# Two attentions on Trainium2: first maxima over 32 rows, stacks in batches, last step's scores over 128 rows, and a causal attention whose norm and projections are one block

## The chip, the cores and the metric

The kernel runs on all 8 cores of one Trainium2 chip. Two cores work on each of the 4 batches. Every core computes the first attention and the local layers for all 1024 positions of its batch (nothing is exchanged between cores), and from the second attention on only half of the query tiles: its own 512 positions. Its last output is the residual of those. The time is the device time of the slowest core, in microseconds (us).

The engines of a core are named as in the profile: PE is TensorE (matrix products), PEld its weight loads, DVE is VectorE, ACT is ScalarE, POOL is GpSimd, SP is SyncE, which here issues the DMAs. A q marks an engine's queue (SPq).

## What is computed

```python
x = x + L0_attn(layernorm(x))     # 16 heads of 8, RMS-normed q and k, softmax over all 1024 keys
x = x + L0_ffn(layernorm(x))      # 6 local layers: windowed attention (16 heads of 64), gated MLP
x = x + L1_attn(layernorm(x))     # causal, latent, one shared k and v head
x = x + L1_ffn(layernorm(x))      # gated MLP, inputs and weights quantised to FP4

def L0_attn(x):                   # x (4, 1024, 128) float32
    q, k, v = split(x @ Wqkv.T + bqkv, 3)
    q, k = rmsnorm(heads(q)) * wq, rmsnorm(heads(k)) * wk
    return softmax(q @ k.T) @ heads(v) @ Wo.T + bo

def L1_attn(x):
    latent = x @ Wc_down                                   # 128 -> 64
    q = heads(latent @ Wq_up)                              # 64 -> 16 heads of 8
    k, v = split(latent @ Wkv_up, 2)                       # 64 -> one k and one v of 8
    return softmax(causal(q @ k.T / sqrt(8))) @ v @ Wc_proj
```

## The kernel before

Activations lie with features on the 128 partitions and tokens along the free dimension. `XR` (128 x 1024) is the residual of the batch, `XQ` (128 x 512) that of the core's own query tiles. `build` calls five stages one after the other: `full_attention`, `local_transformer`, `multi_query_attention`, `fp4_mlp`, `store_residual`. Each is a block of one program per engine, with semaphores between them; a stage starts on an engine when all engines have left the one before.

Both attentions are made by `attend`, which is given a `source` that makes q, k and v: `head_projection` for the first, `latent_projection` for the second. The second has a block of its own in front, `layer_norm_all` with the tag `pl_ln`, which writes the normed `pl_XN`.

**The norms.** A layer norm is: mean by a matmul with `ones_mean`, centred by DVE, squared by ACT, variance by narrow matmuls of one column, `pow` by POOL, and the inverse deviation spread to all partitions by matmuls with the identity (L150 in the head, L173 for the inverse RMS norms of q and k, and in `layer_norm_all`). DVE multiplies. An fp32 matmul is recorded as two instructions.

**Stacks.** Heads go in groups of four (`NGRP` = 4 groups, `GRP` = 4 heads in a group); head j of a group lies on partitions 32j to 32j+31, with 8 dimensions used. `stack(i)` copies 32 rows of q or k as a high and a low part (L437, L438, a `select` matmul each, both into one PSUM bank) so that each head's 32 rows hold what a product in fp32r needs; ACT moves the bank to `QS` or `KS` (L574). For the first attention there are 8 stacks of k (2 halves of the keys by 4 groups) and 8 of q; `stacks_for[0]`, the first three, are what step 0 needs. `QX` is a copy of four heads' queries with zeros in the other heads' rows, so that a matmul over all 128 rows gives one head's scores. SP writes it from `QS` by DMA (`place_queries`, L391).

**Maxima.** For each step n (a block of 512 queries and a group of heads: 8 steps in the first attention, 4 in the second) the largest score of each query must be known. `maximum_scores` (L451) multiplies `QX` with `KS` over 128 rows into one of three PSUM banks `pM`; DVE reduces it (L661), 32 times a step in the first attention and 24 in the second, half of those behind a matmul that adds the causal mask; then one reduction gives `neg_max` (L665). `turn` transposes it, DVE copies it to `shift`, POOL splits it into two parts, and SP writes both into spare rows of `QS` by two DMAs (`place_shift`, L381), so that the step's scores come out with the maximum already taken off.

**Steps.** `step(n)` makes 8 units: scores of 128 keys by 512 queries for each of four heads (L533, 32-row matmuls in pairs on different rows of the array), a mask matmul in the causal one, exponentials by ACT (L586), and the product with the values (`mix`, L523). At the end of a step ACT copies the sums (`z_sb`, L588). In the causal attention a unit has only the columns from `first_col` on.

The order on PE and DVE is written out in `aside`: maxima, turns, inversions, normalisations and projections have a due place, and `run_aside(until)` emits what is due. All 32 maxima of step 0 and some 11 of step 1 stand before step 0 (`START = NM + LATER + 10`), with the remaining stacks strewn among them, one after every two maxima; later maxima run beside the steps.

While the first attention starts, DVE also quantises the last MLP's weights (the `guest`, tiles named `fw`). In `local_layers` the MLP works on chunks of 256 tokens; the residual of all six layers is kept in `XA` and added to `XR` at the end, by two DVE instructions over all 1024 tokens (L1774).

## Time and profile before

| what | us |
|---|---|
| median of 3 timed runs | 1461.35 (1460.71 to 1462.37) |
| the profiled execution, its own time | 1469.78 |
| its span, first to last instruction, on its slowest core (core 1) | 1468.0 |
| spans of its 8 cores | 1465.8, 1468.0, 1453.6, 1459.0, 1455.7, 1456.0, 1452.2, 1459.2 |

The trace is that of core 1. The profile shows of each engine when it was busy and what ended its idle time. PEclk is TensorE's granted clock as a share of 2.4 GHz: 1.00 is full speed, 0.50 is 1.2 GHz; on the page it is given in tenths by slice, 9 standing for 90% or more. A timeline row groups the instructions of one line that follow one another.

| stage, first attention to end (core 1) | from, us | to, us |
|---|---|---|
| head: norm, projections, first stacks | 0 | 42.72 |
| maxima ahead of step 0 | 42.72 | 83.40 |
| steps of the first attention | 83.40 | 287.97 |
| its end, norm of the local layers, six local layers | 287.97 | 1236.19 |
| norm, projections, stacks of the second attention | 1237.93 | 1277.22 |
| its maxima and steps | 1277.22 | 1397.93 |
| its end, the MLP in FP4, the store | 1397.93 | 1468.0 |

### The profile page before, as it was taken

How to read it: one execution, taken by the hardware profiler on the slowest of the kernel's cores; microseconds unless marked ns; L12 is line 12 of the kernel's file. 1: busy time of each engine (PE TensorE's matmuls, PEld its weight loads, DVE VectorE, ACT ScalarE, POOL GpSimd, SP SyncE). 2: the span in 40 equal slices, each digit the busy share in tenths (PEclk: the TensorE clock that was granted, in tenths of full speed). 3: DMA queues.
4: the chain of work that ended last, by engine and by line, in shares of the span. 5: the costliest groups of instructions: out<-in, count | busy, mean ns of one | idle time of the engine just before them, and what ended most of it. 6: DMA issues, size and time to landing. Idle time of an engine off the chain costs nothing. (4 is left out here: it accounts for less than half of the span.)

```text
span 1468.0 us, 32413 instructions; the slowest of 8 cores (1452.2 to 1468.0 us)
## 1 busy us (share of the span) xinstructions
PE 1338.2 (91%) x12275; PEld 891.6 (61%) x12275; DVE 1135.0 (77%) x1827; ACT 927.3 (63%) x1600; POOL 881.7 (60%) x457
## 2 busy tenths in 40 slices
PE   7899999867999999999999999999999996699954
PEld 6333333245777777777777777777777774344332
DVE  3577788169999999999999999999999962276135
ACT  3246556636777778777777777778777761224412
POOL 3034240069998899889988998899888830100011
PEclk8568899978999999999999999999999996589755
DMA  2000000062454445544544454445444330100000
GB/s 58 15 9 16 9 17 2 2 163 72 107 124 99 102 102 124 99 101 99 128 98 99 98 131 98 96 101 131 92 88 88 87 73 0 40 9 9 2 1 7
DMA packets 229273, 102.61 MB, mean 70 GB/s; under 512 B 210960, under 2 KB 213840, under 8 KB 228992
## 3 DMA queue, kind: packets, MB, share of 16 engines
q1 hardware_dynamic: 228928, 99.96, 30.2%
q8 instruction: 99, 1.62, 0.5%
q0 software_dynamic: 192, 0.59, 0.1%
q14 instruction: 54, 0.44, 0.1%
HBM read 71.41 MB, written 25.56 MB: 66 GB/s over the span
## 5 line engine op out<-in xcount | busy, mean ns | idle before, releaser
L1538 POOL TENSOR_TENSOR lt_rn<-lt_ssg,lt_mhalf 128x16 f32<-128x16 f32 x96 | 278.1, 2902 | 35.9 <-DVE lt_ssg L1638 33.3
L661 DVE TENSOR_REDUCE att_row_max<-att_pM 128x1 f32<-128x512 f32 (+1 forms) x352 | 214.8, 659 | 85.0 <-PE att_pM L451 57.2
L1546 POOL TENSOR_TENSOR lw_rot_c<-lw_qn,lt_tab_g 128x1024 f32<-128x1024 f32 x96 | 266.2, 2773 | 0.0
L586 ACT ACTIVATE att_PT<-att_pS 128x1024 f32<-128x1024 f32 (+3 forms) x192 | 166.9, 916 | 108.9 <-PE att_pS L533 62.9
L1656 DVE TENSOR_TENSOR lt_rot_s<-lw_qn,lt_tab_g 128x512 f32<-128x512 f32 x192 | 194.5, 1053 | 3.6
L606 POOL CAST att_shift_parts<-att_shift 16x128 fp32r<-16x128 f32 x12 | 3.4, 279 | 294.6 <-DVE att_shift L671 294.6
L451 PE MATMUL att_pM<-att_KS,att_QX 128*128 128x512 f32 (+1 forms) x352 | 157.4, 523 | 14.0 <-DMA att_QX<-att_QS 5.1
L1645 DVE TENSOR_TENSOR lw_qn<-lt_raw,lt_rn 128x1024 f32<-128x1024 f32 x96 | 155.1, 1616 | 0.7 <-POOL lt_rn L1538 0.5
L1203 PE MATMUL lt_pP<-lw_w_hi,lt_x_hi 128*128 128x512 f32 x288 | 146.9, 510 | 8.5 <-DVE lw_w_lo L1603 4.1
L1562 POOL TENSOR_TENSOR lt_rot_s<-lt_rot_s,lw_rot_c 128x1024 f32<-128x1024 f32 x48 | 140.4, 2926 | 7.4 <-DVE lt_rot_s L1656 0.6
L1630 DVE TENSOR_REDUCE lt_ss<-lt_sq 128x8 f32<-128x512 f32 x192 | 128.2, 668 | 10.5 <-ACT lt_sq L1395 9.0
L451 PEld LDWEIGHTS att_pM<-att_KS,att_QX 128*128 128x128 f32 x352 | 68.7, 220 | 106.4 <-DVE att_row_max L661 75.8
L1393 ACT ACTIVATE lt_raw<-lt_pP 128x512 f32<-128x512 f32 x192 | 116.4, 606 | 11.4 <-PE lt_pP L1205 5.3
L1395 ACT ACTIVATE lt_sq<-lt_pP 128x512 f32<-128x512 f32 x192 | 117.7, 613 | 5.4 <-DVE lt_ss L1630 5.4
L1416 ACT ACTIVATE lt_z_t<-lt_pT 128x512 f32<-128x512 f32 x96 | 53.9, 596 | 99.8 <-PE lt_pT L1210 98.7
L1445 ACT ACTIVATE lw_k_t<-lt_pT 64x512 f32<-64x512 f32 x192 | 113.7, 592 | 4.2 <-PE lt_pT L1210 1.7
L1205 PE MATMUL lt_pP<-lw_w_hi,lt_x_lo 128*128 128x512 f32 x288 | 115.0, 399 | 0.0
L1204 PE MATMUL lt_pP<-lw_w_lo,lt_x_hi 128*128 128x512 f32 x288 | 114.6, 398 | 0.0
L1210 PE MATMUL lt_pT<-ident,lt_rot_s 128*128 128x128 f32 x768 | 101.8, 276 | 9.0 <-ACT lt_q_t L1416 4.3
L1262 PE MATMUL lt_pZ<-lw_v_blk,lt_ex_t 128*32 128x128 f32 x3072 | 103.8, 275 | 3.9 <-DVE lt_z_n L1693 1.6
L523 PE MATMUL att_pZ<-att_PT,att_VS 128*32 128x512 f32 (+3 forms) x768 | 105.7, 627 | 1.2 <-ACT att_PT L586 1.2
L1210 PEld LDWEIGHTS lt_pT<-ident,lt_rot_s 128*128 128x128 f32 x768 | 89.0, 142 | 28.4 <-issue 14.1
(282 smaller groups left out, 2716.6 us busy)
## 6 DMA issues: line engine op xcount, KB each, us to landing
lw_v_blk<-lt_v SPq DMA_DIRECT2D x384, 128.0 KB, 4.3
lt_v<-lt_v_sb SPq DMA_DIRECT2D x48, 512.0 KB, 4.9
lw_stage<-l_wqkv SPq DMA_DIRECT2D x30, 256.0 KB, 3.2
att_QX<-att_QS SPq DMA_DIRECT2D x48, 64.0 KB, 2.0
lw_w_o<-l_wo SPq DMA_DIRECT2D x6, 512.0 KB, 5.4
lw_w<-l_w SPq DMA_DIRECT2D x6, 341.0 KB, 5.2
lw_w<-l_w SPq DMA_DIRECT2D x6, 192.0 KB, 5.8
lw_qn<-l_wqkv SPq DMA_DIRECT2D x4, 256.0 KB, 4.1
```

The lines of the kernel that those rows point to most:

```text
L451: mm = pe.matmul(bank[:, 0:width], QX[:, n % 2, j, qt * P:(qt + 1) * P], KS[:, kg, kh * CH:kh * CH + width], start=True, stop=not diagonal)
L586: act.activation(PT[:, (2 * i + h) % 4, :, c0:CH], pS[h][:, :, c0:CH], ACT.Exp).then_inc(exps, 1)
L661: dve.tensor_reduce(row_max[:, j * QSLOT + qt, kh:kh + 1], bank[:, 0:width], AX.X, ALU.max).then_inc(slot_read, 1)
L1203: pe.matmul(pP[c % 2][:, :], x_hi[n % 2][:, :], w_hi[b][:, cols], start=True, stop=False)
L1210: mm = pe.transpose(pT[bank][:, k * P:(k + 1) * P], src(k), ident[:, :])
L1395: act.activation(sq[:, c % 2], pP[c % 2][:, :], ACT.Square).then_inc(proj_read, 1)
L1538: pool.tensor_tensor(rn[:, side], ssg[:, side], mhalf[:, :].to_broadcast([P, LH]), ALU.pow).then_inc(rn_ready, 1)
L1546: pool.tensor_tensor(rot_c[:, side], qn[:, side], bcast_mid(tab_g[:, 0, side, :], LH), ALU.mult).then_inc(rot_c_ready, 1)
L1562: pool.tensor_tensor(rot_s[:, 0], rot_s[:, 0], rot_c[:, 0], ALU.add).then_inc(rot_q_ready, 1)
L1630: dve.tensor_reduce(ss[:, side, 8 * half:8 * half + 8], sq[:, half].rearrange("p (h n) -> p h n", n=LD), AX.X, ALU.add).then_inc(ss_done, 1)
L1645: dve.tensor_tensor(qn[:, side], raw[:, side], bcast_last(rn[:, side], LD), ALU.mult).then_inc(qn_ready, 1)
L1656: mm = dve.tensor_tensor(rot_s[:, side, :, 32 * h:32 * h + 32], qn[:, side, :, 32 - 32 * h:64 - 32 * h], bcast_mid(tb, LH), ALU.mult)
```

## The change

1. The matmuls with the identity that spread the inverse deviations, in `head_projection` and in `layer_norm_all` (called for the local layers and for the last MLP), become transposes.
2. In step 0 of both attentions the maxima are taken from `QS` and `KS` over the 32 rows of a head, not from `QX`. `place_queries(0)` goes; `QX` serves from step 1 on.
3. The stacks are grouped in `batches`: three single ones, then in the first attention two of three stacks of k, one of three of q and one of four of q, in the second one of three of q; in a batch all high parts come before all low parts, and they go to up to four banks. They stand behind 6, 12 and 18 maxima of step 0, the fourth behind all 32.
4. In the last step of both attentions the scores are made over 128 rows from `QX` and the whole `KS`. Its shift is written to `QX` by eight DMAs of one row each in place of two into `QS`.
5. The last addition `XR` + `XA` is made by chunks of 256 tokens, behind each chunk of the last layer's MLP.
6. `pl_ln` goes. `latent_projection` folds the centring matrix `center` and the latent weights into one matrix `folded` (128 x 144), projects `XR` itself, and scales q, k and v by the inverse deviations. `center` and `own` are loaded at the start of the kernel, the masks of the causal attention are made by DVE with the select matrices, and the values are scaled and written by DVE in place of ACT.

```diff
+        sp.dma_start(center[:, :], d["c_center"]).then_inc(later_loaded, 16)
+        sp.dma_start(own[:, :], d["own_tiles"]).then_inc(later_loaded, 16)
...
-                mm = pe.matmul(pA[u][:, t * P:(t + 1) * P], rs[:, u, t:t + 1].to_broadcast([P, P]), ident[:, :], start=True, stop=True)
+                mm = pe.transpose(pA[u][:, t * P:(t + 1) * P], rs[:, u, t:t + 1].to_broadcast([P, P]), ident[:, :])
...
-                    mm = pe.matmul(dst[:, t * P:(t + 1) * P], rinv_wide[:, u, s, t], ident[:, :], start=True, stop=True)
+                    mm = pe.transpose(dst[:, t * P:(t + 1) * P], rinv_wide[:, u, s, t], ident[:, :])
...
-    stacks = []
-    for qb in range(QBLK):
-        for g in range(NGRP):
-            if g < KG and qb == 0:
-                stacks += [(1, u, g) for u in range(KHALVES)]
-            stacks.append((0, qb, g))
+    batches = [[(1, u, 0)] for u in range(KHALVES)] + [[(0, 0, 0)]]
+    batches += [[(1, u, g) for g in range(1, KG)] for u in range(KHALVES) if KG > 1]
+    batches += [[(0, qb, g) for g in range(1 if qb == 0 else 0, NGRP)] for qb in range(QBLK)]
+    FIRST = KHALVES + 1
+    stacks = [s for batch in batches for s in batch]
     stacks_for = [max(i for i, s in enumerate(stacks) if s in ((0, qb, g), (1, KHALVES - 1, min(g, KG - 1)))) + 1 for qb, g in steps]
...
+            if causal:
+                dve.wait_ge(w_loaded, 48)
+                dve.tensor_copy(mask[:, :, :], mask_f[:, :, :]).then_inc(masks_set, 1)
+                dve.tensor_copy(ident_b[:, :], ident[:, :]).then_inc(masks_set, 1)
+                dve.wait_ge(rows_set, 1)
...
                 for a in range(2):
-                    sp.dma_start(QS[3 * HD + a:P:32, qb, g].bitcast(F32).rearrange("j (t q) -> j t q", q=P),
-                                 shift_parts[:, a, :].bitcast(F32)).then_inc(shift_placed[n % 2], 16)
+                    if n < NS_ - 1:
+                        sp.dma_start(QS[3 * HD + a:P:32, qb, g].bitcast(F32).rearrange("j (t q) -> j t q", q=P),
+                                     shift_parts[:, a, :].bitcast(F32)).then_inc(shift_placed[n % 2], 16)
+                        continue
+                    for j in range(GRP):
+                        row = 32 * j + 3 * HD + a
+                        sp.dma_start(QX[row:row + 1, n % 2, j].bitcast(F32).rearrange("o (t q) -> o t q", q=P),
+                                     shift_parts[j * QSLOT:(j + 1) * QSLOT, a, :].bitcast(F32)).then_inc(shift_placed[n % 2], 16)
...
-                if n >= 2:
+                if n >= 3:
...
-            place_queries(0)
...
-            def stack(i):
-                side, u, g = stacks[i]
+            def stack(batch):
+                side, u, _ = batch[0]
                 high, low, ready, count = src["parts"](side, u)
-                rows = slice(0, HD) if side and causal else slice(32 * g, 32 * g + 32)
-                bank = pS[i // 2 % 2][:, i % 2]
+                first = stacks.index(batch[0])
                 pe.wait_ge(ready, count)
-                pe.wait_ge(stack_read, max(i - 3, 0))
-                pe.matmul(bank, select[rows, 2 * side], high[rows], start=True, stop=False)
-                pe.matmul(bank, select[rows, 2 * side + 1], low[rows], start=False, stop=True).then_inc(stacked, 1)
+                pe.wait_ge(stack_read, max(first + len(batch) - 4, 0))
+                for part, half in ((high, 0), (low, 1)):
+                    for i, (_, _, g) in enumerate(batch, first):
+                        rows = slice(0, HD) if side and causal else slice(32 * g, 32 * g + 32)
+                        mm = pe.matmul(pS[i // 2 % 2][:, i % 2], select[rows, 2 * side + half], part[rows],
+                                       start=half == 0, stop=half == 1)
+                        if half:
+                            mm.then_inc(stacked, 1)
...
-                    pe.wait_ge(qx_placed[n % 2], 16 * GRP * (n // 2 + 1))
+                if n and i == 0:
+                    pe.wait_ge(qx_placed[n % 2], 16 * GRP * (n // 2 + n % 2))
                 pe.wait_ge(slot_read, max(at - SLOT_BANKS + 1, 0))
-                mm = pe.matmul(bank[:, 0:width], QX[:, n % 2, j, qt * P:(qt + 1) * P],
-                               KS[:, kg, kh * CH:kh * CH + width], start=True, stop=not diagonal)
+                q_rows = QX[:, n % 2, j] if n else QS[rows_of(j), qb, g]
+                k_rows = KS[:, kg] if n else KS[rows_of(j), kg]
+                mm = pe.matmul(bank[:, 0:width], q_rows[:, qt * P:(qt + 1) * P], k_rows[:, kh * CH:kh * CH + width],
+                               start=True, stop=not diagonal)
                 if diagonal:
                     mm = pe.matmul(bank[:, width - 2 * P:width], ident_b[:, :], mask[:, 1], start=False, stop=True)
...
-                pe.wait_ge(shift_placed[n % 2], 32 * (n // 2 + 1))
+                last = n == NS_ - 1
+                pe.wait_ge(shift_placed[n % 2], 32 * (n // 2 + 1) + (96 if last else 0))
...
-                            mm = pe.matmul(pS[h][:, k, c0:CH], KS[rows_of(j), kg, i * P:(i + 1) * P],
-                                           QS[rows_of(j), qb, g, c0:CH], start=True, stop=not causal)
+                            q_rows = QX[:, n % 2, j] if last else QS[rows_of(j), qb, g]
+                            k_rows = KS[:, kg] if last else KS[rows_of(j), kg]
+                            mm = pe.matmul(pS[h][:, k, c0:CH], k_rows[:, i * P:(i + 1) * P], q_rows[:, c0:CH],
+                                           start=True, stop=not causal)
...
-            for i in range(stacks_for[0]):
-                stack(i)
+            for batch in batches[:FIRST]:
+                stack(batch)
             if causal:
                 pe.wait_ge(masks_set, 2)
-            for i in range(stacks_for[0], len(stacks)):
-                run_aside(2 * (i - stacks_for[0] + 1))
-                stack(i)
+            for k, batch in enumerate(batches[FIRST:]):
+                run_aside(6 * (k + 1) if k < 3 else NM)
+                stack(batch)
...
+    def tensor(pe):
+        for u in range(2):
+            pe.matmul(pC[u][:, :], center[:, :], XR[:, cols(u)], start=True, stop=True).then_inc(centred, 1)
+        pe.wait_ge(loaded, 32)
+        pe.matmul(pW[0][:, 0:FOLD], down_t[:, :], up[:, :], start=True, stop=True).then_inc(through_ps, 1)
+        for u in range(2):
+            pe.wait_ge(sq_ready, u + 1)
+            for t in range(CH // P):
+                k = u * CH // P + t
+                mm = pe.matmul(pVar[u][:, k:k + 1], sq[:, u, t * P:(t + 1) * P], ones_mean[:, 0:1], start=True, stop=True)
+            mm.then_inc(var_ready, 1)
+        pe.wait_ge(through_ready, 1)
+        pe.matmul(pW[1][:, 0:FOLD], center[:, :], through[:, :], start=True, stop=True).then_inc(folded_ps, 1)
+        pe.wait_ge(folded_ready, 1)
+        for u in range(2):
+            pe.matmul(pK[u][0:HD, :], folded[:, P:P + HD], XR[:, cols(u)], start=True, stop=True).then_inc(k_ps, 1)
+        pe.wait_ge(own_ready, 1)
+        pe.matmul(pQ, folded[:, 0:P], XQ[:, :], start=True, stop=True).then_inc(q_ps, 1)
+        for u in range(2):
+            pe.wait_ge(rs_ready, u + 1)
+            for t in range(CH // P):
+                k = u * CH // P + t
+                mm = pe.transpose(pRK[u][0:HD, t * P:(t + 1) * P], rs[:, k:k + 1].to_broadcast([P, HD]), ident[:, :])
+            mm.then_inc(k_spread, 1)
+        pe.wait_ge(rs_own_ready, 1)
+        for t in range(OWN // P):
+            mm = pe.transpose(pRQ[:, t * P:(t + 1) * P], rs_own[:, t:t + 1].to_broadcast([P, P]), ident[:, :])
+        mm.then_inc(q_spread, 1)
+        for t in range(QT):
+            mm = pe.matmul(pV[:, t * HD:(t + 1) * HD], XR[:, t * P:(t + 1) * P], folded[:, P + HD:FOLD], start=True, stop=True)
+        mm.then_inc(v_ps, 1)
...
+        dve.tensor_scalar(by_tiles(part[:, :]), tiles_of(XR, 0), own[:, 0:1], None, ALU.mult).then_inc(own_ready, 1)
+        dve.wait_ge(own_ready, 1)
+        dve.scalar_tensor_tensor(out=by_tiles(XQ[:, :]), in0=tiles_of(XR, 1), scalar=own[:, 1:2], in1=by_tiles(part[:, :]),
                                  op0=ALU.mult, op1=ALU.add).then_inc(own_ready, 1)
...
+        dve.wait_ge(own_ready, 2)
+        dve.wait_ge(through_ps, 1)
+        dve.tensor_copy(through[:, :], pW[0][:, 0:FOLD]).then_inc(through_ready, 1)
+        for u in range(2):
+            dve.wait_ge(var_ready, u + 1)
+            dve.tensor_scalar(ve[:, half_tiles(u)], pVar[u][:, half_tiles(u)], LN_EPS, None, ALU.add).then_inc(ve_ready, 1)
         lead["vector"](dve)
+        dve.wait_ge(rs_ready, 2)
+        dve.tensor_scalar(rs_part[:, :], of_parity(rs, 0), own[:, 0:1], None, ALU.mult).then_inc(rs_parted, 1)
+        dve.wait_ge(rs_parted, 1)
+        dve.scalar_tensor_tensor(out=rs_own[:, :], in0=of_parity(rs, 1), scalar=own[:, 1:2], in1=rs_part[:, :],
+                                 op0=ALU.mult, op1=ALU.add).then_inc(rs_own_ready, 1)
+        for u in range(2):
+            dve.wait_ge(k_raw_ready, u + 1)
+            dve.wait_ge(k_spread, u + 1)
+            dve.tensor_tensor(kn[:, cols(u)], k_raw[:, cols(u)], pRK[u][0:HD, :], ALU.mult).then_inc(k_ready, 1)
+        dve.wait_ge(q_raw_ready, 1)
+        dve.wait_ge(q_spread, 1)
+        dve.tensor_tensor(qn[:, :], q_raw[:, :], pRQ[:, :], ALU.mult).then_inc(q_ready, 1)
         for u in range(2):
             dve.wait_ge(k_hi_ready, u + 1)
             dve.tensor_tensor(k_low[:, cols(u)], kn[:, cols(u)], k_high[:, cols(u)], ALU.subtract).then_inc(k_lo_ready, 1)
         dve.wait_ge(q_hi_ready, 1)
         dve.tensor_tensor(q_low[:, :], qn[:, :], q_high[:, :], ALU.subtract).then_inc(q_lo_ready, 1)
...
     def scalar(act):
         for u in range(2):
-            act.wait_ge(lat_ps, u + 1)
-            act.activation(lat[:, cols(u)], pL[u + 1][0:LAT, :], ACT.Copy).then_inc(lat_ready, 1)
-        act.wait_ge(lat_ps, 3)
-        act.activation(lat_own[:, :], pL[0][0:LAT, :], ACT.Copy).then_inc(lat_ready, 1)
+            act.wait_ge(centred, u + 1)
+            act.activation(sq[:, u], pC[u][:, :], ACT.Square).then_inc(sq_ready, 1)
+        act.wait_ge(folded_ps, 1)
+        act.activation(folded[:, :], pW[1][:, 0:FOLD], ACT.Copy).then_inc(folded_ready, 1)
         for u in range(2):
             act.wait_ge(k_ps, u + 1)
-            act.activation(kn[:, cols(u)], pK[u][0:HD, :], ACT.Copy).then_inc(k_ready, 1)
+            act.activation(k_raw[:, cols(u)], pK[u][0:HD, :], ACT.Copy).then_inc(k_raw_ready, 1)
+        act.wait_ge(q_ps, 1)
+        act.activation(q_raw[:, :], pQ, ACT.Copy, scale=float(HD) ** -0.5).then_inc(q_raw_ready, 1)
+        for u in range(2):
             act.wait_ge(k_ready, u + 1)
             act.activation(k_high[:, cols(u)], kn[:, cols(u)], ACT.Copy).then_inc(k_hi_ready, 1)
...
+                        if lk == DEPTH - 1:
+                            dve.wait_ge(f_added, k + 1)
+                            for half in range(2):
+                                rows = slice(half * LD, (half + 1) * LD)
+                                mm = dve.tensor_tensor(XR[rows, k0:k0 + FC], XR[rows, k0:k0 + FC],
+                                                       XA[rows, k0 + half:k0 + half + FC], ALU.add)
+                            mm.then_inc(summed, 1)
...
-            dve.wait_ge(f_added, CHUNKS)
-            for half in range(2):
-                rows = slice(half * LD, (half + 1) * LD)
-                mm = dve.tensor_tensor(XR[rows, :], XR[rows, :], XA[rows, half:half + TOK], ALU.add)
-            mm.then_inc(summed, 1)
-            dve.wait_ge(summed, 1)
+            dve.wait_ge(summed, NT // 2)
...
-    with ExitStack() as ctx:
-        XN = ctx.enter_context(nc.sbuf_tensor("pl_XN", [P, TOK], F32))
-        layer_norm_all(nc, "pl_ln", XR, XN, ident, ones_mean)
-        def source(sb, ps, sem, sem2, VS, lead):
-            return latent_projection(nc, d, XN, XR, XQ, sb, ps, sem, sem2, VS, lead)
-        attend(nc, d, "att1", XQ, ident, w, source, causal=True)
+    def source(sb, ps, sem, sem2, VS, lead):
+        return latent_projection(nc, d, XR, XQ, ident, ones_mean, center, own, sb, ps, sem, sem2, VS, lead)
+    attend(nc, d, "att1", XQ, ident, w, source, causal=True)
```

## Rows read from the trace of the kernel before

**Rows 1.** The page: first line, granted clock in 40 slices of 36.7 us.
```profile
span 1468.0 us, 32413 instructions; the slowest of 8 cores (1452.2 to 1468.0 us)
...
PEclk8568899978999999999999999999999996589755
```

**Rows 2.** Timeline: start us, us, engine, line, operation, tiles, count, [idle before, releaser].
```profile
10.89 3.76 PE L150 MATMUL att_pM<-ident,att_rs 128*128 128x128 f32 x16
...
27.14 6.58 PE L173 MATMUL att_pS<-ident,att_rinv_wide 128*128 128x128 f32 x32 [1.97 <-DVE att_rinv_wide L203]
...
30.96 1.41 DVE L209 SCALAR_TENSOR_TENSOR att_qkn<-att_PT,att_gain,att_pS 128x512 f32<-128x512 f32 x2 [2.29 <-PE att_pS L173]
...
38.05 0.60 ACT L574 ACTIVATE att_QS<-att_pS 128x512 fp32r<-128x512 f32 x1 [0.17 <-PE att_pS L438]
...
38.72 1.36 DVE L710 TENSOR_TENSOR att_fw_xn<-att_fw_raw,att_fw_inv 128x1152 f32<-128x1152 f32 x1
...
38.74 13.94 SPq L391 DMA_DIRECT2D att_QX<-att_QS  x8
...
42.72 1.19 PE L451 MATMUL att_pM<-att_KS,att_QX 128*128 128x512 f32 x2 [4.71 <-issue]
```

**Rows 3.** Timeline: first maxima and first scores of the first attention.
```profile
48.12 1.29 DVE L661 TENSOR_REDUCE att_row_max<-att_pM 128x1 f32<-128x512 f32 x2 [1.01 <-PE att_pM L451]
...
77.14 0.19 DVE L665 TENSOR_REDUCE att_neg_max<-att_row_max 128x16 f32<-128x32 f32 x1
...
78.94 5.47 DVE L661 TENSOR_REDUCE att_row_max<-att_pM 128x1 f32<-128x512 f32 x9
...
83.40 0.80 PE L533 MATMUL att_pS<-att_QS,att_KS 32*128 32x512 f32 x4
```

**Rows 4.** Windows: length; busy (x) of PE, PEld, DVE, ACT, POOL; granted clock; DMA.
```profile
10.00:20.00 10.00, 10.00 (x44) 7.81 (x45) 2.56 (x5) 2.16 (x4) 4.06 (x6) 1.00 0.19 60
90.00:100.00 10.00, 10.00 (x41) 2.94 (x34) 5.56 (x9) 3.88 (x4) 0.00 (x0) 0.58 0.00 0
120.00:130.00 10.00, 10.00 (x52) 3.53 (x50) 8.12 (x14) 5.82 (x6) 0.00 (x0) 0.81 0.01 1
270.00:280.00 10.00, 9.95 (x48) 2.67 (x48) 0.25 (x1) 7.64 (x8) 0.00 (x0) 0.66 0.01 1
1380.00:1390.00 10.00, 10.00 (x46) 2.93 (x38) 0.49 (x1) 2.90 (x5) 0.00 (x0) 0.50 0.00 0
```

**Rows 5.** Timeline: around the last step of the first attention.
```profile
262.35 1.13 SPq L381 DMA_DIRECT2D att_QS<-att_shift_parts  x2
...
267.56 0.60 ACT L588 ACTIVATE att_z_sb<-att_pZ 128x512 f32<-128x512 f32 x1 [1.19 <-PE att_pZ L523]
...
287.97 0.60 ACT L588 ACTIVATE att_z_sb<-att_pZ 128x512 f32<-128x512 f32 x1 [1.19 <-PE att_pZ L523]
```

**Rows 6.** Timeline: from the local layers' end to the second attention's first maxima.
```profile
1233.74 2.45 DVE L1774 TENSOR_TENSOR XR<-XR,lt_XA 64x1024 f32<-64x1024 f32 x2
...
1237.93 3.41 PE L887 MATMUL pl_ln_pA<-XR,ones_mean 128*128 128x512 f32 x4 [5.25 <-PEq L50]
...
1272.12 0.60 ACT L574 ACTIVATE att_QS<-att_pS 128x512 fp32r<-128x512 f32 x1 [0.17 <-PE att_pS L438]
...
1277.22 0.55 PE L451 MATMUL att_pM<-att_KS,att_QX 128*128 128x256 f32 x1 [5.14 <-DMA att_QX<-att_QS]
...
1295.67 0.18 DVE L665 TENSOR_REDUCE att_neg_max<-att_row_max 128x16 f32<-128x32 f32 x1
```

**Rows 7.** Timeline: around the last step of the second attention.
```profile
1371.63 0.60 ACT L588 ACTIVATE att_z_sb<-att_pZ 128x512 f32<-128x512 f32 x1 [0.55 <-PE att_pZ L523]
...
1377.23 0.69 PE L533 MATMUL att_pS<-att_QS,att_KS 32*128 32x384 f32 x2
...
1397.33 0.60 ACT L588 ACTIVATE att_z_sb<-att_pZ 128x512 f32<-128x512 f32 x1 [0.77 <-PE att_pZ L523]
```

**Rows 8.** Timeline: transposes in the last MLP's stage.
```profile
1417.17 1.11 PE L1965 MATMUL fx_pX<-ident,fx_x_in 128*128 128x128 f32 x4 [2.35 <-ACT fx_x_in L1987]
```

138 lines of the change are left out of this document (65 added, 73 removed).

## The prediction

> **What bounds the kernel now.** I read the page first. The span is 1468.0 us, and the line of granted clocks shows where TensorE ran at half speed: at the start of the first attention, around its end, and over most of the last fifth [rows 1]. The long middle (the six local layers, some 900 us) is at 9 and the change hardly touches it. So I read the timeline of the two attentions, start and end.
>
> First attention. Its last query stack is written at 38.65; then TensorE waits until 42.72 for copies QS to QX, which SyncE issues from 38.74 [rows 2]. After that a pattern with a period of 2.30 us repeats: one stack (two 32-row matmuls that accumulate in one bank), two maxima, DVE busy 1.29 and idle about 1 [rows 3]. DVE's last reduction of step 0 is at 77.14 and the first score at 83.40. With nothing between, nine reductions take 5.47, 0.608 each [rows 3]. So this stretch is bound by TensorE at 1.2 GHz, and by DVE if TensorE does less. The clock's mean over 90 to 100 is 0.58, over 120 to 130 it is 0.81 [rows 4]: at 0.50 up to about 97, then 0.81 (0.08 of 0.31 is a quarter of the window).
>
> Second attention. XR is complete at 1236.19 and TensorE starts the norm at 1237.93; the last stack of the first step is written at 1272.72, the first maximum starts at 1277.22, and the maxima of step 0 end at 1295.67 [rows 6]. No engine is full there: it is a chain through DMA, four engines and two blocks. Its last step takes 1372.23 to 1397.93, 25.7 us [rows 7], in which TensorE is busy 10.00 of 10 at clock 0.50 [rows 4]. That step is TensorE's, and its clock's.
>
> **The change, part by part.** The sum is made for core 1 of the profiled execution.
>
> 1. Spreads as transposes (head). An fp32 matmul is two records: here 16 take 3.76 for 8 tiles, 0.235 each [rows 2], while a transpose of an equal tile is one, 4 in 1.11 or 0.28 each with its start [rows 8]. For the norm's spread, the second lane ends about 1.2 earlier. For the inverse norms, the 32 records of 6.58 become 16, 3.3 [rows 2]; DVE's chain that starts at 30.96 behind them starts about 2.1 earlier (the first lane's half). Together -3.3, between -2 and -3.5. The same edit ahead of the local layers I cost at 0: GpSimd clears a large tile and ScalarE copies weights at the same time, and the block ends with them; without that cover it would give another -1.4. Ahead of the last MLP nothing covers it, and 4 tiles at half of 0.47 give -1.0.
>
> 2. First maxima from the 32-row stack. The wait of 4.0 (38.65 to 42.72) goes, but DVE isn't free at 39.5: the guest's work on the weights ends at 40.08 [rows 2], until now hidden in that wait. So DVE starts at 40.1 in place of 43.6. Then 32 reductions at 0.608 are 19.5. The stacks come in three batches of three among them and one of four after. Four 32-row matmuls on different row groups go together in 0.80 [rows 3], so a batch is two such groups, at most 1.6; three banks hold 1.2 of DVE's work, so each batch leaves a bubble of about 0.6: 1.8. The reduction ends at 61.4 in place of 77.14, and step 0 starts 6.26 later as now, plus 0.7 for the fourth batch: 68.4 for 83.40, -15.0. What is queued behind each batch on TensorE is the next maximum, for which DVE waits. If the groups did not go together, the batches would cost 9 single matmul pairs, some 5 us more. Copies for step 1 now wait for the tenth stack, read about 54, and take 4; they are needed at 61. Shift and QX copies keep their order on SyncE. Bounds -9 and -16.
>
> 3. Last step's scores over 128 rows, first attention. SyncE issues eight small copies where two take 1.13 [rows 5]: from 262.35 at 0.45 to 0.57 each the last is issued at 265.5 to 266.4, and lands about 1.9 later, against a first score at 267.4. So 0 to +1. The pairs of scores no longer go together (0.43 instead of half that at 2.4 GHz, an estimate from rows 3's 0.80 at 1.2 GHz), but ScalarE's exponentials cover it nearly. The stretch is 267.56 to 287.97 [rows 5] with a drop to 0.66 in one window [rows 4]; that drop may go, worth 1 to 2. Sum +0.5, between -2 and +2.
>
> 4. Last residual sum per chunk. Two DVE adds of 1024 columns, 2.45 [rows 6], become two of 256 after the last chunk, 0.8: -1.65. The three earlier pairs (2.4 in all) fall into a pipeline where DVE has little room; I charge 0.75. Sum -0.9, between -1.65 and +0.8.
>
> 5. Norm and projections of the second attention as one block. Now: 1237.93 to 1272.72, 34.8, and 4.5 more to the first maximum [rows 6]. After, from the block's start: two centring matmuls as the norm's two now, 3.41 [rows 6]; weights through and variance columns (16 records) to 6.4 if the clock is 2.4 GHz, to 8.0 if it is 1.2; folding, its copy by ScalarE, 7.7 or 9.6; K, K and Q, three fp32 matmuls of 0.85 per record at 1.2 GHz, 10.3 or 14.7; 12 transposes, 11.6 or 17.0; V, 16 records at 0.21 as the inverse norms' at 1.2 GHz [rows 2] or at an estimated 0.13, 13.7 or 20.4. DVE's products and low parts end at 15.2 or 19.9, under V when slow. Three single stacks and ScalarE's copy: 17.0 or 24.2. The first maximum follows at once, since no QX copy is waited for and the masks are made early. Against 39.3 that is -22 or -15. The clock was 0.50 over most of this stretch, on other cores nearly all of it, so I take 21.3, nearer the slow end: -18.0. The two loads are issued at 0 and 0.4 and needed at 3.4; the own-half selection and the select copy lie under TensorE.
>
> 6. First maxima of the second attention. Here a 128-row mask follows each diagonal maximum, so 32-row and 128-row matmuls alternate, and neither hides the other's weight load. The last step shows such a pair of 32-row matmuls with 384 columns at 1.2 GHz: 0.69 [rows 7]. I get about 1.04 per unit of 512 with mask and 0.82 per unit of 256, 0.61 without mask: 8 of each, 19.8, plus a batch of 1.3 and 0.9 to DVE, 22. From the stack that is 1277.2 to 1295.67 = 18.5 now. So +3.5 at 1.2 GHz, less the two stacks that are batched, already counted: +2.5; -4 if the clock is up. The clock, which rose at 1288 now, would rise later, in step 1's maxima (128 rows): up to +1.5. I take +2 (-4 to +5).
>
> 7. Last step's scores, second attention. 25.7 at 1.2 GHz [rows 7]. At 2.4 GHz, the first attention's last step, 20.4 for 8 units of full width [rows 5], scaled by the causal columns (20 of 32) gives 12.8; masks and short matmuls make it about 16.5. Scores over 128 rows keep more of the array at work where, after the maxima end, the clock fell. If it holds, -9; if it falls for a part, -6; if it falls as now, +1 for the eight copies. I take -6.5.
>
> Sum: -3.3 -1.0 -15.0 +0.5 -0.9 -18.0 +2.0 -6.5 = **-42.2**.
>
> A page of the Trainium skill speaks against part 1: TensorE: Matmul & The Clock Gate, Part 4: PE-mode transpose, says that transposes don't count as the array being busy in the way matmuls do, so that the full clock doesn't come on for them. What it would do here is rival C; no stretch of this trace holds transposes alone at the full clock.
>
> **Own time and median.** The profiled execution took 1469.78, its span 1468.0. The three timed runs have median 1461.35, 8.4 less; cores 0 and 1 were held at 0.81 for some 85 us (97 to 182) in the profiled one [rows 4], which I take to be chance. 1469.8 - 42.2 = 1427.6 for this execution, and 1461.35 - 42.2 = **1419** for a median.
>
> **Rivals.**
> A. The clock of the last steps falls as before (128-row scores or not). Speaking for it: the array is 10.00 of 10 busy at 0.50 in 1380 to 1390 already, so being busy did not raise it. Against: only the 128-row maxima ended before it fell. Then part 7 is +1: 1427.
> B. Everything is quick: block 5 at 2.4 GHz (-22), maxima 6 at -4, last step -9. 1419 - 4 - 6 - 2.5 = 1406.5. Against it: 0.50 in these stretches today.
> C. The head's clock falls sooner. It is 1.00 over 10 to 20, a window that the norm's spread opens with 3.76 us of 10.00 busy [rows 2, 4]. If transposes, or half as many records, let it fall behind the spread, the other 6.2 us of that window's matmuls take up to twice as long; I take half of that, +3: 1422. Against: TensorE stays busy ahead of and behind them.
> D. Batching fails: 32-row matmuls into neighbouring banks wait for one another. +5 in part 2, +1 in part 6: 1425.
> E. The other side: maxima over a quarter of the rows leave TensorE's clock at 1.2 GHz far into the steps. A step of eight units takes 20.4 at the full clock [rows 5] and at most twice that at half; as ScalarE's and DVE's share doesn't double I take 14 of the 20.4 as the price of a step; from three whole steps more at 1.2 GHz on, the gain of 42 is gone; four give 1475. Against: the eleven maxima just ahead of step 0, and all of its work, are as now, and the clock rose 14 us into it.
>
> **Numbers.** Forecast's own case (parts within their middle values) 0.46; A 0.19; B 0.12; C 0.10; D 0.09; E 0.04. The first has 1410 to 1428 as its own range. The range 1405 to 1433 takes in A to D with the slow ends of parts 2 and 5, and leaves out E and the ends of B. A difference of 0.2%, 3 us, is about what a measurement of this kernel tells from none. Faster 0.96, within 0.2% 0.01, slower 0.03.
>
> **What would show it.** Right: first maximum at about 36 and step 0 at 65; DVE's reductions back to back with about four bubbles; two norm-and-projection blocks become one with the first maximum some 21 us after its start; the second attention's last step at 16 to 20 us with a clock near 1. Wrong: clock rows of 0.5 beyond 100 us, bubbles of 2 us and more at a batch, masks that make the second attention's first maxima longer than 24 us, a last step held by the copies of the shift.

## The result

The changed kernel takes 1418.87 us (median of 4 runs, 1417.39 to 1423.12) against 1461.4 us (1460.71 to 1462.37). The ratio is 0.9711, with a 95% interval of 0.9697 to 0.9725. Forecast were 1419, between 1405 and 1433. Of every kernel only executions are compared whose two dies ran alike. As the slowest of eight cores scatters by some 5 us, the experiments are also read by the median over a run's cores: 1454.8 before (mean of 19 runs), 1411.4 after (8 runs), a difference of 43.4.

The sum came out at the forecast, but its terms did not all. This table has the means over the cores of a profiled execution: before, 8 cores; after, 16 cores of two executions (the second from experiment e12).

| stretch | before, us | after, us | change | forecast |
|---|---|---|---|---|
| start to first score of step 0 | 83.4 | 64.8 | -18.6 | -18.3 (parts 1, 2) |
| step 0 of the first attention | 28.3 | 25.6 | -2.7 | 0 |
| its steps 1 to 6 | 147.4 | 145.4 | -2.0 | 0 |
| its last step, and its end | 30.1 | 32.1 | +2.0 | +0.5 (part 3) |
| local layers with their norm | 940.4 | 940.6 | +0.2 | -0.9 (part 4) |
| second attention, block to first maximum | 39.1 | 17.8 | -21.3 | -18.0 (part 5) |
| its first maxima to the first score | 23.4 | 26.2 | +2.8 | +2.0 (part 6) |
| its step 0 | 25.1 | 27.2 | +2.1 | in part 6 |
| its steps 1 and 2 | 45.4 | 45.4 | 0.0 | 0 |
| its last step | 24.7 | 17.0 | -7.7 | -6.5 (part 7) |
| its end, the MLP, the store | 71.4 | 70.0 | -1.3 | -1.0 (part 1) |

Steps 1 to 6 differ only because cores 0 and 1 of the profiled execution of before were held at 0.81 from 97 to 182 us. The same makes up 0.9 of the 2.7 in step 0, which took 27.4 on the six other cores. Where single rows are compared below, the core is named.

### The profile page after: what moved, and what is told of

Its sections match the earlier page's. It is cut to its first block and busy times, and to the rows that moved or that the text cites. A ratio compares the mean times of both kernels' runs of the same rounds, so it can differ in the third digit from the quotient of the medians.

```text
span 1415.6 us, 32302 instructions; the slowest of 8 cores (1409.4 to 1415.6 us)
## 1 busy us (share of the span) xinstructions
PE 1291.4 (91%) x12233; PEld 873.7 (62%) x12233; DVE 1133.8 (80%) x1834; ACT 924.1 (65%) x1597; POOL 882.1 (62%) x457
## 5 line engine op out<-in xcount | busy, mean ns | idle before, releaser
L472 PE MATMUL att_pM<-att_KS,att_QX 128*128 128x512 f32 (+1 forms) x296 | 120.6, 477 | 4.3 <-DVE att_row_max L683 3.0
L1356 PE MATMUL lt_pS<-lw_k_t,lt_q_t 128*32 128x128 f32 x3072 | 103.8, 276 | 0.0
L472 PEld LDWEIGHTS att_pM<-att_KS,att_QX 128*128 128x128 f32 x296 | 53.3, 197 | 75.0 <-DVE att_row_max L683 54.7
```

Of the source, the lines that this page charges most:

```text
L472: mm = pe.matmul(bank[:, 0:width], q_rows[:, qt * P:(qt + 1) * P], k_rows[:, kh * CH:kh * CH + width], start=True, stop=not diagonal)
```

## The profile after

The page of the changed kernel: its first line and the granted clock in 40 slices of 35.4 us. Compared with [rows 1], the third slice is at 9 in place of 6, and the third from the end, in which most of the second attention's last step lies, at 9 in place of 7.

```profile
span 1415.6 us, 32302 instructions; the slowest of 8 cores (1409.4 to 1415.6 us)
...
PEclk8599999879999999999999999999999998569965
```

The head in the timeline of core 3 (columns as in [rows 2]): spreads of the norm and of the inverse norms, last stack, first maxima.

```profile
13.01 1.11 PE L152 MATMUL att_pM<-ident,att_rs 128*128 128x128 f32 x4 [0.39 <-POOL att_rs L241]
...
23.04 3.47 PE L168 MATMUL att_pS<-att_head_mean,att_PT 128*128 128x16 f32 x16 [0.59 <-ACT att_PT L226]
...
28.48 3.68 PE L175 MATMUL att_pS<-ident,att_rinv_wide 128*128 128x128 f32 x16 [1.97 <-DVE att_rinv_wide L205]
...
37.49 0.60 ACT L598 ACTIVATE att_QS<-att_pS 128x512 fp32r<-128x512 f32 x1 [0.17 <-PE att_pS L453]
...
38.16 1.36 DVE L732 TENSOR_TENSOR att_fw_xn<-att_fw_raw,att_fw_inv 128x1152 f32<-128x1152 f32 x1
...
39.43 19.48 DVE L683 TENSOR_REDUCE att_row_max<-att_pM 128x1 f32<-128x512 f32 x32
...
58.95 0.18 DVE L687 TENSOR_REDUCE att_neg_max<-att_row_max 128x16 f32<-128x32 f32 x1
```

What stood in [rows 3] as a period of 2.30 us is one row now: 32 reductions in 19.48, 0.609 each, without any bubble, right behind the guest's work on the weights, as forecast. The transposes of the inverse norms are 16 in 3.68 where 32 matmuls took 6.58 [rows 2].

TensorE's clock while this goes on, by windows of core 1 (columns as in [rows 4]):

```profile
50.00:60.00 10.00, 9.79 (x25) 4.83 (x24) 9.41 (x17) 3.14 (x6) 0.00 (x0) 0.50 0.10 26
60.00:70.00 10.00, 9.23 (x32) 3.80 (x31) 9.40 (x16) 6.55 (x7) 8.58 (x9) 0.84 0.11 28
70.00:80.00 10.00, 10.00 (x60) 3.90 (x56) 8.80 (x15) 6.10 (x7) 1.20 (x2) 1.00 0.01 2
```

The first score is at 64.23 on this core, and the clock is 1.00 from 63 on; before, on core 1, it rose only 14 us into step 0 [rows 3, 4].

The last step of the first attention, core 0: the shift's eight copies, the copy that ends the step before, the first score, and the copy that ends the last step.

```profile
228.60 4.99 SPq L396 DMA_DIRECT2D att_QX<-att_shift_parts  x8
...
233.82 0.60 ACT L612 ACTIVATE att_z_sb<-att_pZ 128x512 f32<-128x512 f32 x1 [1.19 <-PE att_pZ L545]
...
234.70 1.19 PE L557 MATMUL att_pS<-att_QX,att_KS 128*128 128x512 f32 x4 [0.95 <-DMA att_QX<-att_shift_parts]
...
256.32 0.60 ACT L612 ACTIVATE att_z_sb<-att_pZ 128x512 f32<-128x512 f32 x1 [1.19 <-PE att_pZ L545]
```

The copies took 4.99 us to issue where two took 1.13 [rows 5], and TensorE waited 0.95 for the last.

The second attention on core 2, from its block's first matmul to the first maximum:

```profile
1208.64 3.75 PE L838 MATMUL att_pM<-XR,center 128*128 128x512 f32 x4 [3.65 <-PEq L50]
...
1215.10 0.29 ACT L907 ACTIVATE att_folded<-att_pS 128x144 f32<-128x144 f32 x1 [2.07 <-PE att_pS L848]
...
1221.18 1.85 PE L865 MATMUL att_pS<-att_folded,XR 128*128 128x8 f32 x16
...
1225.11 0.60 ACT L598 ACTIVATE att_QS<-att_pS 128x512 fp32r<-128x512 f32 x1
...
1225.80 0.44 PE L472 MATMUL att_pM<-att_KS,att_QS 32*128 32x256 f32 x1 [0.77 <-issue]
1226.17 0.39 PE L475 MATMUL att_pM<-att_mask,att_ident_b 128*128 128x256 bf16 x1
```

It took 17.2 us where [rows 6] show 39.3. The windows of the same core are the block, the maxima, step 0 and, at the end, the last step:

```profile
1208.00:1226.00 18.00, 16.09 (x65) 8.42 (x65) 7.32 (x18) 6.84 (x12) 6.54 (x7) 0.78 0.21 52
1226.00:1246.00 20.00, 19.74 (x49) 8.38 (x48) 13.53 (x24) 1.57 (x3) 0.00 (x0) 0.50 0.06 13
1252.00:1278.00 26.00, 24.99 (x172) 11.76 (x171) 14.82 (x29) 12.11 (x18) 0.72 (x2) 0.93 0.07 18
...
1325.00:1335.00 10.00, 9.39 (x70) 4.19 (x68) 0.25 (x1) 7.66 (x10) 0.00 (x0) 1.00 0.02 3
```

Two things differ from before, in opposite directions. The last step runs at 1.00 (0.50 in [rows 4]). The maxima run at 0.50 all through; on core 2 of the kernel before, the windows of the block, the maxima and step 0 were:

```profile
1236.00:1258.00 22.00, 15.97 (x34) 7.25 (x34) 5.33 (x11) 7.27 (x13) 4.33 (x4) 0.58 0.16 42
1262.00:1281.00 19.00, 17.84 (x50) 9.39 (x50) 12.65 (x24) 1.79 (x3) 0.00 (x0) 0.68 0.06 15
1286.00:1312.00 26.00, 25.29 (x172) 11.66 (x171) 15.08 (x29) 12.12 (x18) 0.73 (x2) 0.93 0.08 20
```

## The experiments

Each kernel is the changed one with one edit, timed beside the kernel before on the same chip. "Cores" is the median over the cores of a run, mean over the runs; the changed kernel has 1411.4.

| label | edit | time, us (range) | ratio to before, interval | cores |
|---|---|---|---|---|
| e1 | last steps over 32 rows | 1422.8 (1420.5 to 1424.1) | 0.9731 (0.9702 to 0.9761) | 1416.9 |
| e2 | 128 rows in the second attention's last step only | 1415.9 (1415.7 to 1426.2) | 0.9709 (0.9664 to 0.9755) | 1411.7 |
| e3 | second attention's first maxima over 128 rows | 1414.9 (1412.0 to 1416.4) | 0.9677 (0.9652 to 0.9702) | 1406.5 |
| e5 | first attention's first maxima over 128 rows | 1423.4 (1420.2 to 1435.3) | 0.9758 (0.9703 to 0.9813) | 1417.1 |
| e4 | no batches in the first attention | 1415.5 (1414.8 to 1417.9) | 0.9691 (0.9649 to 0.9733) | 1410.3 |
| e6 | norm as a block of its own, old projections | 1422.7 (1422.6 to 1422.9) | 0.9736 (0.9703 to 0.9769) | 1417.0 |
| e7 | XA added in one piece | 1420.9 (1419.1 to 1428.2) | 0.9739 (0.9687 to 0.9791) | 1411.4 |
| e8 | spreads by matmuls | 1422.8 (1422.5 to 1433.2) | 0.9760 (0.9701 to 0.9819) | 1417.1 |
| e9 | e2 and e3 together | 1412.3 (1412.2 to 1415.0) | 0.9639 (0.9554 to 0.9723) | 1404.1 |
| e10 | second attention's last step: half of the heads over 128 rows; first attention's over 32 | 1417.6 (1414.7 to 1420.6) | 0.9666 (0.9599 to 0.9733) | 1409.0 |
| e11 | only the head's norm spread by matmuls | 1421.5 (1416.3 to 1428.9) | 0.9696 (0.9629 to 0.9764) | 1410.5 |
| e12 | none | 1419.6 (1415.1 to 1419.8) | 0.9672 (0.9618 to 0.9727) | 1411.0 |

e9 to e12 ran on the same chip; there e9 is 7.3 us below e12 by the medians.

**e1: the last step over 32 rows**

```diff
-                    if n < NS_ - 1:
+                    if n < NS_ - 1 or not (False):
...
-                last = n == NS_ - 1
+                last = n == NS_ - 1 and (False)
```

> The changed kernel with the last step's scores over 32 rows again in both attentions (the shift by two copies into QS). Theory 1, the 128-row scores hold TensorE's clock in the second attention's last step: that step goes back from 17.0 us to between 22.4 and 25.8 with 0.50 in its windows, the first attention's last step from 21.3 to 20.3 and its end from 10.9 to 10.0; together +4 to +7, a time of 1423 to 1426. Theory 2, the step is shorter for another reason (its place in time, the earlier maxima): it stays near 17.0, the first attention gives 1.9 back, and the time is 1417.

The second attention's last step took 23.4 us on three cores and 25.7 to 25.8 on five, in place of 17.0 on all. Windows of core 2 in that step:

```profile
1326.00:1336.00 10.00, 9.45 (x42) 2.87 (x40) 0.25 (x1) 5.71 (x7) 0.00 (x0) 0.55 0.02 3
1336.00:1346.00 10.00, 10.00 (x48) 3.04 (x46) 0.69 (x1) 3.86 (x6) 0.00 (x0) 0.50 0.00 0
```

TensorE is busy 10.00 of 10 and at 0.50; in the changed kernel it is busy 9.39 at 1.00. Theory 1 holds: the 128-row scores keep the clock in that step; the rest of the change, still there in e1, doesn't.

The first attention's last step went back from 21.6 to 19.8 (means). With 32-row scores the clock fell inside that step on six cores, for 3.4 us (the step took 19.7) or 6.8 us (20.3 to 20.5). On cores 0 and 3 it didn't fall, and the step took 18.5. Core 0, four scores, the two copies that bound the step, and its window:

```profile
237.72 0.51 PE L557 MATMUL att_pS<-att_QS,att_KS 32*128 32x512 f32 x4
237.85 0.60 ACT L612 ACTIVATE att_z_sb<-att_pZ 128x512 f32<-128x512 f32 x1 [1.19 <-PE att_pZ L545]
...
256.40 0.60 ACT L612 ACTIVATE att_z_sb<-att_pZ 128x512 f32<-128x512 f32 x1 [1.19 <-PE att_pZ L545]
...
238.00:256.00 18.00, 14.85 (x98) 3.96 (x94) 0.94 (x2) 15.53 (x17) 0.00 (x0) 1.00 0.01 2
```

In the changed kernel, with 128-row scores, the clock didn't fall in that step on 12 of 16 cores, which took 21.2 to 21.3, here core 1; on the four others it fell for 3.4 us, and they took 22.5 to 22.7.

```profile
234.00:255.00 21.00, 18.80 (x99) 6.72 (x99) 0.94 (x2) 15.89 (x17) 0.00 (x0) 1.00 0.01 2
```

So at the full clock all through, the 128-row form is 2.7 us longer. Of these 0.9 are the wait for the copies; with the rest goes that four scores take 1.19 us one after another, and 0.51 in pairs.

**e2: 128 rows in the second attention only**

```diff
-                    if n < NS_ - 1:
+                    if n < NS_ - 1 or not (causal):
...
-                last = n == NS_ - 1
+                last = n == NS_ - 1 and (causal)
```

> The changed kernel with 128-row scores in the last step of the second attention only. Theory 1, in the first attention that step is held by the exponentials and the eight shift copies only add a wait: last step 20.3 in place of 21.3, its end 10.0 in place of 10.9, so 1.9 less, a time of 1417. Theory 2, there too the 128-row scores keep the clock up and pay for the copies: the time is 1419 or more.

In the profiled execution the first attention's last step took 19.7 to 20.3 on seven cores, in place of 21.2 to 22.7, and its end 10.0 on six (mean 10.2), in place of 10.5 (mean); the core medians of two of its three runs are 1410. Theory 1 holds by these stretches. Neither the time of the slowest core, 1415.9 with one run at 1426.2, nor the cores' 1411.7 tells it from the changed kernel.

**e3 and e5: the first maxima over 128 rows again**

```diff
+            if causal:
+                place_queries(0)
             place_queries(1)
...
-                q_rows = QX[:, n % 2, j] if n else QS[rows_of(j), qb, g]
-                k_rows = KS[:, kg] if n else KS[rows_of(j), kg]
+                q_rows = QX[:, n % 2, j] if n or causal else QS[rows_of(j), qb, g]
+                k_rows = KS[:, kg] if n or causal else KS[rows_of(j), kg]
```

This is e3, with the waits on `qx_placed` as before; e5 has `not causal` in its place.

> The changed kernel with the second attention's step 0 maxima over 128 rows from QX, as before, waiting for its copies. Theory 1, the 128-row maxima raise TensorE's clock before the scores begin and the 32-row ones don't: from the last stack the wait is about 4.7, maxima 18.4, to the first score 4.9, step 0 25.6 in place of 20.6, 5.7 and 28.8 with no wait: 1 less in sum, a time of 1418. Theory 2, the clock comes at its time whatever the rows: step 0 stays at 28.8 and the copies' wait is lost, +3, a time of 1422.

The wait for the copies came back: block to first maximum 21.6 in place of 17.8. The maxima then took 15.1 in place of 20.5 and step 0 24.4 on six cores, 28.8 on two. From the block's start to the end of step 0 it is 67.1 us in place of 71.2 (means). Windows of core 2, the maxima and step 0:

```profile
1228.00:1243.00 15.00, 14.70 (x50) 8.20 (x49) 12.70 (x24) 1.57 (x3) 0.00 (x0) 0.70 0.07 18
1248.00:1273.00 25.00, 23.98 (x174) 11.44 (x173) 15.32 (x29) 12.36 (x18) 0.73 (x2) 1.00 0.09 22
```

The clock rose 3 us after the first 128-row maximum on four cores and 9.5 after it on the other four. On two of the first four it fell again inside step 0, for some 10 us, and there that step took 28.8. Theory 1 holds, and by more than its number.

The clock isn't the whole of it. While both kernels are still at 0.50 (core 2), a maximum, its mask and the start of the next maximum are, in the changed kernel:

```profile
1229.00 0.79 PE L472 MATMUL att_pM<-att_KS,att_QS 32*128 32x512 f32 x1
1229.72 0.39 PE L475 MATMUL att_pM<-att_mask,att_ident_b 128*128 128x256 bf16 x1
1230.04 0.79 PE L472 MATMUL att_pM<-att_KS,att_QS 32*128 32x512 f32 x1
```

and in e3:

```profile
1229.47 0.78 PE L474 MATMUL att_pM<-att_KS,att_QX 128*128 128x512 f32 x1
1230.05 0.44 PE L477 MATMUL att_pM<-att_mask,att_ident_b 128*128 128x256 bf16 x1
1230.14 0.78 PE L474 MATMUL att_pM<-att_KS,att_QX 128*128 128x512 f32 x1
```

From start to start that is 1.04 us where 32-row maxima alternate with 128-row masks, and 0.67 where both use 128 rows.

The maxima were shorter than before too (15.1 against 18.5). On core 2 of before each of three single stacks held up the next maximum by 1.15 us; in e3 one batch of three does so once, for 1.15, which is 2.3 less. The clock also rose sooner, 3 to 9.5 us after the first maximum in place of 11 to 17.

> The changed kernel with the first attention's step 0 maxima over 128 rows from QX, behind its copies; the batches stay. Theory 1, rows make the clock: with the reductions back to back at 0.61 us and 128-row matmuls the clock is up before the first score at about 68, step 0 takes 23.9 on all cores in place of 24.2 to 26.2, and the maxima's end moves only by the wait for the copies, +3: a time of 1421. Theory 2, the clock stays at 0.50 through the maxima as in the kernel before, and TensorE is again what the maxima wait for: 34 us in place of 20.8 from first to last, a time of 1433.

Neither number came. The timeline of core 3 of e5:

```profile
41.04 3.61 PE L474 MATMUL att_pM<-att_KS,att_QX 128*128 128x512 f32 x6 [4.73 <-issue]
41.91 3.68 DVE L685 TENSOR_REDUCE att_row_max<-att_pM 128x1 f32<-128x512 f32 x6 [3.55 <-PE att_pM L474]
...
46.57 3.68 DVE L685 TENSOR_REDUCE att_row_max<-att_pM 128x1 f32<-128x512 f32 x6 [0.97 <-PE att_pM L474]
...
55.87 8.46 DVE L685 TENSOR_REDUCE att_row_max<-att_pM 128x1 f32<-128x512 f32 x14 [0.98 <-PE att_pM L474]
```

The copies cost 3.9 (first maximum at 41.3 in place of 37.3), each batch leaves a bubble of 0.97 us on DVE, and the stretch is 23.3 us. The clock rose on two cores 18 us after the first maximum, on the others 29 to 40; step 0 took 24.8 in place of 25.6 (means), with 24.1 on five cores. With two rows of the result, the four combinations in the first attention, first maximum to last reduction:

| | stack after every two maxima | batches |
|---|---|---|
| maxima over 128 rows | 34.4 (before) | 23.3 (e5) |
| maxima over 32 rows | 20.9 (e4) | 20.8 (after) |

**e4: 32-row maxima without batches**

```diff
+    batches = batches if causal else [[one] for batch in batches for one in batch]
-                run_aside(6 * (k + 1) if k < 3 else NM)
+                run_aside((6 * (k + 1) if k < 3 else NM) if causal else 2 * (k + 1))
```

> The changed kernel with the first attention's stacks one by one, a stack after every two maxima as before; the maxima stay over 32 rows. Theory 1, at 1.2 GHz the two matmuls of a single stack hold TensorE for 0.9 us, so two maxima and a stack take 2.0 us for 1.2 of DVE's: 13 times 0.8, so the stretch from first maximum to the last reduction is 31 us in place of 20.8, a time of 1429. Theory 2, 32-row matmuls of neighbouring row groups run beside each other whether batched or not, and DVE stays the bound: 21 to 23 us, a time of 1419 to 1421.

Theory 2, with 20.9 us just under its 21 to 23: one row on DVE, as in the changed kernel.

```profile
38.23 19.61 DVE L684 TENSOR_REDUCE att_row_max<-att_pM 128x1 f32<-128x512 f32 x32
```

A single stack among 32-row maxima costs nothing; what cost 11 us before was the single stack among 128-row maxima. Either edit alone takes that away, so the two gains don't add.

**e6: the old norm and projections**

```diff
+        layer_norm_all(nc, "pl_ln", XR, XN, ident, ones_mean)
...
+            return latent_projection(nc, d, XN, XR, XQ, sb, ps, sem, sem2, VS, lead)
```

`latent_projection` is that of the kernel before; `layer_norm_all` keeps its transposes.

> The changed kernel with the second attention's norm as a block of its own and the projections through the latent, as before; all else as changed. Theory 1, the chain is as long as before less the wait for QX: from the block's start to the first maximum 33 to 34.5 us in place of 17.3, a time of 1435. Theory 2, a good part of the 21.9 us came from the clock and from the wait: less than 10 us are lost, a time under 1429.

Block to first maximum took 26.5 (mean) in place of 17.8: 8.7 for the fold, where 39.1 to 17.8 are 21.3. Theory 2. Its windows on core 2, first the norm, then the projections:

```profile
1206.00:1216.00 10.00, 7.23 (x28) 4.19 (x28) 3.08 (x6) 1.26 (x2) 2.11 (x3) 0.67 0.00 0
1216.00:1232.00 16.00, 10.95 (x35) 4.93 (x35) 5.83 (x11) 7.26 (x13) 4.32 (x4) 0.71 0.23 59
```

Of the other 12.6 us, 3.8 are the wait for QX (e3); with the rest go a shorter spread and a clock of 0.67 and 0.71 where the kernel before had 0.50 and 0.58 on that core (its block starts at 1224.0; the second of these windows stands above):

```profile
1224.00:1236.00 12.00, 10.68 (x36) 8.05 (x36) 3.08 (x6) 1.26 (x2) 2.08 (x3) 0.50 0.00 0
```

Why the clock was higher with the same matmuls in front of it isn't settled. Step 0 then ran at full clock on all cores, 24.14 in place of 27.2, so by the cores the fold gave 1417.0 - 1411.4 = 5.6 in the end, not 8.7.

**e7: XA added in one piece**

```diff
-                        if lk == DEPTH - 1:
...
+            dve.wait_ge(f_added, CHUNKS)
+            for half in range(2):
+                rows = slice(half * LD, (half + 1) * LD)
+                mm = dve.tensor_tensor(XR[rows, :], XR[rows, :], XA[rows, half:half + TOK], ALU.add)
```

> The changed kernel with the addition of XA to XR in one piece at the end of the local layers. Theory 1 (as forecast), the three early additions cost the last layer about 0.75 and the late one saves 1.65: the six layers with their norm get 0.9 longer, a time of 1420. Theory 2, the three early additions of 0.85 each delay VectorE in a layer that it bounds by as much as the end saves: no difference in the median of the cores (within 0.4).

Norm and layers together took 940.3 (mean), with 940.6 in the changed kernel and 940.4 before; the cores have 1411.4 both ways. Theory 2.

**e8 and e11: spreads by matmuls**

```diff
-                mm = pe.transpose(pA[u][:, t * P:(t + 1) * P], rs[:, u, t:t + 1].to_broadcast([P, P]), ident[:, :])
+                mm = pe.matmul(pA[u][:, t * P:(t + 1) * P], rs[:, u, t:t + 1].to_broadcast([P, P]), ident[:, :], start=True, stop=True)
```

e11 has this edit in the head alone (L152), e8 at L175 and in `layer_norm_all` too.

> The changed kernel with the spreads of the norms by matmuls with the identity again (head, local layers' norm, last MLP's norm; the second attention's block keeps its transposes). Theory 1 (as forecast), the head is 3.3 longer and the last norm 1.0: first maximum at 40.3, a time of 1423. Theory 2, transposes do not hold the clock and the matmuls do: with matmuls the projections run at full clock on, the head is longer by less than 2, a time of 1420 to 1421.

First maximum at 38.9 (mean) in place of 37.3: the head's transposes gave 1.6, not 3.3, which is Theory 2's "less than 2". The last norm to the end took 61.6 against 60.2, 1.4 (forecast 1.0). The time, 1422.8, is the one that Theory 1 gave, but not by its terms: the first score came 2.0 later (66.8 for 64.8), and step 0 of the first attention took 26.7 in place of 25.6: the clock rose 7.6 us or more behind the first score on all cores, while in the changed kernel it rose ahead of it on seven of 16. The cores have 5.7 more; two of them were held up in the local layers of the profiled execution by 16 us.

> The changed kernel with only the head's norm spread by matmuls with the identity; the inverse norms of q and k, and all others, stay transposes. Theory 1, the transposes of the norm let the clock fall sooner and so paid back part of what they saved: with matmuls the full clock holds some 4 us longer, past 25 us, the squares' means come back to 2.3 us, and the first maximum is where it is now (37.0, within 0.3) or earlier. Theory 2, they saved time and cost none: it is 1.2 later, 38.2.

Theory 1, and beyond, though the full clock holds 3.4 us longer and past 25 us on three cores only: the first maximum is at 36.4 (mean), 0.9 earlier than with transposes. Core 3 of e11, spread, second squares' means, inverse norms:

```profile
11.86 3.76 PE L152 MATMUL att_pM<-ident,att_rs 128*128 128x128 f32 x16
...
23.41 1.96 PE L168 MATMUL att_pS<-att_head_mean,att_PT 128*128 128x16 f32 x16 [0.59 <-ACT att_PT L226]
...
27.34 3.67 PE L175 MATMUL att_pS<-ident,att_rinv_wide 128*128 128x128 f32 x16 [1.97 <-DVE att_rinv_wide L205]
```

The same means took 3.47 us in the changed kernel on this core. The stretch of high clock that begins at 14 to 19 us, about where the norm's spread ends, lasts 6.8 us on 15 of 16 cores of the changed kernel, and 10.2 on seven of eight here. So the clock fell at 22 to 24 us in the profile above (up to 25.6 in e12), here at 24 to 26. In the time of the whole kernel it is within the scatter (cores 1410.5).

**e9: the two together**

> The changed kernel with 128-row scores in the second attention's last step only, and with that attention's step 0 maxima over 128 rows from QX behind its copies. Theory 1, the two gains are independent: from the runs alone 1.6 and 0.9 in the first attention, and 3 to 6 in the second (65.8 from the block's start to step 0's end in place of 69.5 to 72.4): a time of 1411 to 1413. Theory 2, one clock event is shared, as the last step's high clock stands on what went before it: the last step of the second attention is over 17.1, and the time is 1415 or more.

Theory 1. The last step of the second attention is 17.0, the stretch from its block to the end of step 0 66.4, the first attention's last step 19.9. This version beats both kernels: 1412.3 us, with 1419.6 for the changed kernel on the same chip.

**e10: half of the heads**

```diff
-                            q_rows = QX[:, n % 2, j] if last else QS[rows_of(j), qb, g]
-                            k_rows = KS[:, kg] if last else KS[rows_of(j), kg]
+                            q_rows = QX[:, n % 2, j] if last and h == 0 else QS[rows_of(j), qb, g]
+                            k_rows = KS[:, kg] if last and h == 0 else KS[rows_of(j), kg]
```

> The changed kernel with the second attention's last step scored over 128 rows for two of its four heads only, over 32 rows for the other two; the first attention's last step over 32 rows. Theory 1, what holds the clock is how much of the array the matmuls keep at work: with half of it the clock falls on some cores or for a part, the last step takes between 18 and 23 us. Theory 2, a few 128-row matmuls are enough and the rest costs nothing: 17.0 or below on all cores, a time of 1416. Theory 3, half does nothing: 23.4 to 25.8 on all cores, a time of 1423.

The second attention's last step took 16.85 to 16.88 on all cores. Theory 2 (its time was 1416, measured are 1417.6): two 128-row scores in four hold the clock as well as four. Core 2, inside that step:

```profile
1320.00:1330.00 10.00, 9.94 (x73) 4.23 (x72) 0.90 (x2) 6.63 (x10) 0.00 (x0) 1.00 0.02 2
```

**e12: the changed kernel again**

> The changed kernel itself, for a comparison on the same chip with the three others: 1419, between 1417 and 1421; its second attention's step 0 at 25.9 or 28.8 by core, its last step at 17.0.

It came as expected in time. Its step 0 in the second attention took 24.4 on two cores, 25.9 on three and 28.8 on three: the moment of the clock's rise differs by core and by execution, and with it every stretch that it touches by 2 to 4 us.

## Why the prediction came out

The total was right: 1419 forecast, 1418.87 measured. Most of its terms missed, by up to 3.3, and the misses cancelled; that the total came so close is luck. By part, and without what the two cores at 0.81 add, the measured terms are -2.9 (part 1), -17.0 (2), -1.8 (step 0, no term of mine), +2.0 (3), +0.2 (4), -21.3 (5), +4.9 (6), -7.7 (7). They sum to -43.6; by the cores the difference is 43.4.

**Part 1, transposes.** The instruction counts and nearly the prices were right (16 transposes in 3.68 for 3.3), the head's gain was 1.6 for 3.3. The failed step is that the matmuls behind the spread keep their speed: the clock fell sooner, which was rival C, at a price of about 1.7 where I had 3. I had also misread the clock of 1.00 over 10 to 20 us in [rows 4]: on that core two projections (L156) take 1.55 us at 14.44 and 1.02 at 17.57, so the full clock came only behind the norm's spread. The Trainium skill (TensorE: Matmul & The Clock Gate, Part 4: PE-mode transpose) says that transposes don't count as TensorE at work as matmuls do; e11 agrees: with matmuls in the norm's spread the high clock behind it lasts 10.2 us in place of 6.8 on most cores. The last norm gave 1.2 to 1.4 for 1.0.

**Part 2, first maxima.** -17.0 for -15.0 (the row's 18.6 less the 1.6 of part 1), outside my bounds of -9 and -16. Only the sum of both parts came out. Right: the wait goes, the guest's work bounds DVE's start, and DVE bounds the stretch. Wrong: the bubbles, 1.8 in all, of which none came, and that batches are needed at all (e4). Rival D didn't happen: 32-row stacks run beside 32-row maxima. Its bubbles are there, 0.97 each, where the maxima use all rows (e5).

**A term that I didn't have.** Step 0 of the first attention became 1.8 shorter on undisturbed cores (27.4 to 25.6). I had its clock rise 14 us into it "as now"; that was so on five cores of before, on the other three it rose 8 us in. Now it rises about 1 us ahead of the first score on seven of 16 cores (step 0 takes 24.1 to 24.2), 8 to 10 us behind it on eight (26.1 to 26.9), and 14 on one (28.7). Counted from the first maximum that is 26 to 41 us in place of 48 to 55. Rival E had the sign wrong: the maxima over a quarter of the rows did not leave the clock low beyond. That the maxima for step 1, over 128 rows, brought it up is likely, but no run here shows it.

**Part 3.** +2.0 for +0.5. The copies' wait was in the bounds (0.95), and the dip of the clock went on 12 of 16 cores, worth 1.2 to 1.9 with 32-row scores (18.5 against 19.7 to 20.5, e1), as I thought. What failed is that the exponentials cover the 128-row scores: at the full clock the step takes 21.3 us with them and 18.5 without. ScalarE is busy 15.89 of 21 us there and TensorE 18.80.

**Part 4.** 0 for -0.9: I charged 0.75 for the three early additions, and they cost what the end saves (e7).

**Part 5.** -21.3 for -18.0. From the block's start to the first maximum I had 24.2 at a low clock and 17.0 at a high one, and took 21.3; the row is 17.2 on core 2, at 0.78. The steps' order was as forecast; the choice between the clocks was wrong.

**Part 6.** +4.9 for +2.0. The maxima are 20.5 us and not 22, and a pair of maximum and mask takes the 1.04 that I had (e3). The mis-sized term is the later clock: I had up to 1.5 for it, and it took 0.8 to the first score and 2.1 in step 0. With the 3.8 saved at the copies, the edit loses 5 us in sum in this attention (e3), whereas it gains there in the first.

**Part 7.** -7.7 for -6.5, and e1 shows the cause. Rival A (the clock falls as before, 128-row scores or not) is refuted: with TensorE busy 10.00 of 10 the clock stayed at 0.50 with 32-row scores, and at 9.39 it was 1.00 with 128-row ones.

## What to carry to other kernels

At a low clock a busy TensorE may need other matmuls, not fewer: the same scores over 128 rows instead of 32, with zeros in the rest, took 17.0 us in place of up to 25.8 in a stretch that TensorE bounds, and cost 2.7 us in one where the clock was up with either form. Look at what follows a short form: 32-row maxima gained 6 us in the first attention against e5 and lost 5 in the second, where 128-row masks stand between them and the clock stayed low behind them. Of two edits aimed at one wait (batches, 32-row maxima) try each alone, as one may be enough.

## What the runs showed of the hardware

TensorE's granted clock doesn't follow the busy share of the profile: 10.00 of 10 us busy at 0.50 with 32-row matmuls (e1), 9.39 of 10 at 1.00 with 128-row ones (after), and half of the scores over 128 rows are enough (e10). At the full clock the 32-row form is the quicker one: 18.5 us for a step that takes 21.3 with 128-row scores (e1). At 0.50, a 32-row maximum with its 128-row mask took 1.04 us, a 128-row maximum with the same mask 0.67 (e3). Single 32-row stacks between 128-row maxima cost 11 us in a stretch of 34, between 32-row maxima nothing (e4, e5). In the profiled execution of before two cores of a die were at 0.81 for some 85 us, the other two of the same die at 1.00; in e11 it was cores 6 and 7, from 62 to 178 us.
